# The last tile of a fused recommender kernel: a gram of 104 columns, its dots stored to DRAM and packed from there

### What is the reference?

```python
e = jnp.stack([tbl_0[ids[:, 0]], ..., tbl_25[ids[:, 25]]], axis=1)   # 2048 x 26 x 128
sd = jnp.einsum('bfd,bd->bf', e, r_dense_features)
ss = jnp.einsum('bfd,bgd->bfg', e, e)
pairs = ss[:, iu, ju]                    # triu, k=1
z = jnp.concatenate([r_dense_features, sd, pairs], axis=1)
h = jnp.concatenate([z, r_dense_features], axis=1)      # 2048 x 607
h = jnp.maximum(h @ W_top1 + b_top1, 0.0)               # 512
h = jnp.maximum(h @ W_top2 + b_top2, 0.0)               # 256
y = h @ W_top3
```

### What was edited?

The last tile's features, gram and copies take the form of all other tiles. Its dots are stored to DRAM, one quarter each by SyncE and ScalarE and two quarters by GpSimd; all three queues then wait until all four stores have landed, and the same 11 pieces are read from DRAM in place of SBUF, over the same three queues. The zeroing of the padding columns of `feats[1]` at the start of the kernel is left out.

```diff
-        feats = [sb(f"feats{u}", [P, (BLOCKS * WIDE, P * PAD)[u]]) for u in range(2)]
+        feats = [sb(f"feats{u}", [P, BLOCKS * WIDE]) for u in range(2)]
...
-        def pack_last_piece(eng, piece, done):
+        def store_within(eng, u, j, done):
+            of_j = dots[j:GRAM:PER, j * (NF - 1) * BLOCKS:(j + 1) * (NF - 1) * BLOCKS]
+            eng.dma_start(within[u][:, :, j * BLOCKS:(j + 1) * BLOCKS],
+                          of_j.rearrange("g (f c) -> g f c", c=BLOCKS)).then_inc(done, 16)
+
+        def pack_piece(eng, u, piece, done):
             f, width, g, n, c, row = piece
-            eng.dma_start(z[1][row:row + n * width, c * P:(c + 1) * P],
-                          dots[g:g + n, f * P:(f + width) * P]).then_inc(done, 16)
+            eng.dma_start(z[u][row:row + n * width, c * P:(c + 1) * P], within[u][g - 1:g - 1 + n, f:f + width]) \
+               .then_inc(done, 16)
...
         def pack_last(eng, queue):
             eng.wait_ge(gram_copied_dve, HALVES * TILES + 2)
             eng.wait_ge(gram_copied_act, HALVES * TILES + 2)
+            if queue == "pool":
+                store_within(eng, 1, 2, within_stored_by_pool)
+                store_within(eng, 1, 3, within_stored_by_pool)
+            else:
+                store_within(eng, 1, ("sp", "act").index(queue), within_stored)
+            eng.wait_ge(within_stored, 16 * (PER * (TILES - 1) + 2))
+            eng.wait_ge(within_stored_by_pool, 16 * 2)
             for piece in last_pieces[queue]:
-                pack_last_piece(eng, piece, (packed_by_pool if queue == "pool" else last_packed)[piece[4]])
+                pack_piece(eng, 1, piece, (packed_by_pool if queue == "pool" else last_packed)[piece[4]])
...
-            dve.memset(feats[1][:, BLOCKS * WIDE:], 0.0).then_inc(setup_done, 1)
...
-                    (copy_gram(copy, h, 0) if there(t + 1) else copy_last_gram(copy, h, (0, 1))) \
-                        .then_inc(gram_copied_dve, 1)
+                    copy_gram(copy, h, 0).then_inc(gram_copied_dve, 1)
...
-                    (copy_gram(copy, h, 1) if there(t + 1) else copy_last_gram(copy, h, (2, 3))) \
-                        .then_inc(gram_copied_act, 1)
+                    copy_gram(copy, h, 1).then_inc(gram_copied_act, 1)
...
-                    if there(t + 1):
-                        at = (h * HALF + c) * WIDE
-                        last = pe.matmul(gp[h % 2][0:GRAM, c * P:c * P + GRAM], feats[u][:, at + PER:at + WIDE],
-                                         feats[u][:, at:at + GRAM], start=True, stop=True)
-                        continue
-                    batch = feats[u][:, :].rearrange("d (b f) -> d b f", f=PAD)
-                    b = (h * HALF + c) * PER
-                    last = pe.matmul(gp[h % 2][0:P - PAD + NF, c * P:c * P + GRAM],
-                                     feats[u][:, b * PAD:(b + PER - 1) * PAD + NF], batch[:, b:b + PER, 0:NF - 1],
-                                     start=True, stop=True)
+                    at = (h * HALF + c) * WIDE
+                    last = pe.matmul(gp[h % 2][0:GRAM, c * P:c * P + GRAM], feats[u][:, at + PER:at + WIDE],
+                                     feats[u][:, at:at + GRAM], start=True, stop=True)
```

More of the change, by code:

```diff
@@ L201, in build @@
         within_stored = sem("within_stored")
+        within_stored_by_pool = sem("within_stored_by_pool")
         packed = [sem(f"packed{u}") for u in range(2)]
@@ L309, in pack @@
                 for j in range(PER):
-                    of_j = dots[j:GRAM:PER, j * (NF - 1) * BLOCKS:(j + 1) * (NF - 1) * BLOCKS]
-                    sp.dma_start(within[u][:, :, j * BLOCKS:(j + 1) * BLOCKS],
-                                 of_j.rearrange("g (f c) -> g f c", c=BLOCKS)).then_inc(within_stored, 16)
+                    store_within(sp, u, j, within_stored)
                 sp.wait_ge(within_stored, 16 * PER * (t + 1))
-                for f, width, g, n, c, row in pieces:
-                    sp.dma_start(z[u][row:row + n * width, c * P:(c + 1) * P],
-                                 within[u][g - 1:g - 1 + n, f:f + width]).then_inc(packed[u], 16)
+                for piece in pieces:
+                    pack_piece(sp, u, piece, packed[u])
             def pair(k):
@@ L366, in copy_gram, with copy_features @@
             return copy(dst[:, :, :, at:at + HALF // 2], src.rearrange("p c (f j) -> p f j c", j=PER))
[L368 to L376, removed]
-            if there(t + 1):
[L378 to L381, removed]
+        def copy_features(copy, u, src, fs):
+            dst = feats[u][:, :].rearrange("d (c f j) -> d f j c", f=NF, j=PER)
+            src = src.rearrange("d f (j c) -> d f j c", j=PER)
             for at, f, n, step in progressions(fs):
@@ L425, in _ @@
             copy(row_of32[:, :], row_of[:, :]).then_inc(setup_done, 1)
-            dve.wait_ge(setup_done, 3)
+            dve.wait_ge(setup_done, 2)
             make_onehot(0, 0)
@@ L530, in _ @@
             act.sem_inc(gram_copied_act, 2)
-            act.wait_ge(setup_done, 3)
+            act.wait_ge(setup_done, 2)
             def copy(dst, src):
@@ L538, in empty_cold @@
                 act.wait_ge(tp_ready[b], turn + 1)
-                copy_features(copy, 2 * k + u, u, tp[b][:, :].rearrange("d (f b) -> d f b", b=P), COLD_GROUPS[i]) \
+                copy_features(copy, u, tp[b][:, :].rearrange("d (f b) -> d f b", b=P), COLD_GROUPS[i]) \
                     .then_inc(tp_copied[b], 1)
@@ L545, in empty_hot @@
                 for u in range(2):
-                    last = copy_features(copy, 2 * k + u, u, tp[b][:, :].rearrange("d (f u b) -> d u f b", u=2, b=P)[:, u],
+                    last = copy_features(copy, u, tp[b][:, :].rearrange("d (f u b) -> d u f b", u=2, b=P)[:, u],
                                          HOT_PAIRS[i])
@@ L559, in place_dense @@
             def place_dense(u, t):
-                copy_features(copy, t, u, dense[:, bass.ds(t * P, P)].rearrange("d (f b) -> d f b", f=1), (0,)) \
+                copy_features(copy, u, dense[:, bass.ds(t * P, P)].rearrange("d (f b) -> d f b", f=1), (0,)) \
                     .then_inc(dense_placed, 1)
@@ L716, in _ @@
             pe.wait_ge(ident_ready, 2)
-            pe.wait_ge(setup_done, 3)
+            pe.wait_ge(setup_done, 2)
             def layer1(u, t):
```

### Where does the old version spend its time?

One profiled execution on the slowest core, in us unless ns is written; L12 is line 12 of the kernel. 1 busy time (PEld: TensorE's weight loads), 2 busy tenths in 40 slices (PEclk: granted clock), 3 DMA queues, 4 the chain that ended last, 5 costly groups with the idle time before them and its releaser, 6 DMA issues.

```text
span 399.1 us, 8457 instructions
## 1 busy us (share of the span) xinstructions
PE 361.3 (91%) x3202; PEld 354.2 (89%) x3202; DVE 252.7 (63%) x437; ACT 176.7 (44%) x327; POOL 282.3 (71%) x298
## 2 busy tenths in 40 slices
PE   0667849998999999999999989999899989999997
PEld 0666839898989999999999989999899989999996
DVE  4998172971889177944888186935788185933172
ACT  2454342244732564425634463436534363426440
POOL 5788777777777777777777777777777777777110
PEclk9998977999999999999999999999999999999999
DMA  6996642434434533452443442452442442422300
GB/s 206 278 248 213 219 85 72 97 91 134 90 79 97 165 78 85 97 155 67 98 96 77 154 88 69 101 166 51 101 92 72 160 87 72 102 58 54 69 22 6
DMA packets 62235, 43.40 MB, mean 109 GB/s; under 512 B 48578, under 2 KB 54688, under 8 KB 61320
## 3 DMA queue, kind: packets, MB, share of 16 engines
q1 hardware_dynamic: 52730, 24.15, 24.3%
q0 software_dynamic: 9312, 18.92, 17.9%
q10 hardware_dynamic: 174, 0.07, 0.1%
HBM read 37.72 MB, written 5.20 MB: 108 GB/s over the span
## 4 chain that ended last, share of the span: by engine, by line
PE 61%; POOL 14%; DVE 9%; issue 6%; DMA 5%; SPq 3%; ACT 1%; POOLq 0%; DVEq 0%
PE tp L636 24%; POOL rows L343 14%; PE gp L666 14%; PE h1p L683 7%; DVE onehot L413 7%; PE tp L647 5%; PE h2p L693 5%; PE h1p L681 2%; DMA rows<-in_tbl,idx 2%; SPq L315 2%; DVE table_part L468 2%; PE gp L671 2%; DMA within<-dots 1%; DMA hot_ids<-in_hot_ids 1%; PE gp L778 1%
## 5 line engine op out<-in xcount | busy, mean ns | idle before, releaser
L343 POOL DMA_INDIRECT rows<-in_tbl,idx x288 | 279.8, 971 | 89.6 <-issue 85.6
L413 DVE TENSOR_SCALAR onehot<-hot_ids,row_of 125x516 fp32r<-125x516 int32 x272 | 180.7, 742 | 3.3 <-DMA hot_ids<-in_hot_ids 2.4
L534 ACT ACTIVATE feats<-tp 128x256 f32<-128x256 f32 (+2 forms) x176 | 110.2, 761 | 122.4 <-PE tp L636 103.7
L636 PE MATMUL tp<-onehot,table_part 125*128 125x256 f32 x1088 | 141.9, 290 | 19.1 <-DVE table_part L468 18.3
L636 PEld LDWEIGHTS tp<-onehot,table_part 125*128 125x128 f32 x1088 | 135.8, 196 | 20.9 <-issue 18.9
L666 PE MATMUL gp<-feats 128*104 128x104 f32 x960 | 95.9, 260 | 4.5 <-ACT feats L534 3.4
L666 PEld LDWEIGHTS gp<-feats 128*104 128x104 f32 x960 | 92.5, 175 | 6.1 <-issue 5.5
L366 DVE COPY dots<-gp 104x416 f32<-104x416 f32 x60 | 35.4, 590 | 75.1 <-PE gp L666 72.5
L534 ACT ACTIVATE dots<-gp 104x416 f32<-104x416 f32 (+1 forms) x68 | 36.0, 530 | 56.4 <-PE gp L666 49.6
L647 PE MATMUL tp<-ident,rows 128*128 128x128 f32 x288 | 45.4, 277 | 10.0 <-DMA rows<-in_tbl,idx 7.7
L683 PE MATMUL h1p<-z,w1z 126*128 126x128 f32 x360 | 50.0, 274 | 0.0
(11 more groups left out here) (43 smaller groups left out, 77.2 us busy)
## 6 DMA issues: line engine op xcount, KB each, us to landing
hot_ids<-in_hot_ids SPq DMA_DIRECT2D x7, 1038.0 KB, 5.9
within<-dots SPq DMA_DIRECT2D x60, 84.5 KB
rows<-in_tbl,idx POOLq DMA_INDIRECT x288
rows<-in_tbl SPq DMA_DIRECT2D x2, 448.0 KB
dots<-in_tbl SPq DMA_DIRECT2D x2, 448.0 KB
hot_ids<-in_hot_ids SPq DMA_DIRECT2D x1, 778.5 KB, 8.6
w1z<-in_W_pairs SPq DMA_DIRECT2D x1, 768.0 KB, 13.9
dense<-in_dense_by_tile SPq DMA_DIRECT2D x1, 640.0 KB, 4.3
```

Source lines behind the costliest of these rows:

```text
L343: pool.indirect_dma_start(rows[u][:, row_at[f] * D:(row_at[f] + 1) * D], None, io[f"tbl_{f - 1}"][:, :], bass.IndirectOffsetOnAxis(idx[u][ ...
L413: made = dve.tensor_scalar(to, found, row_of32[0:K, c:c + 1], None, ALU.is_equal)
L534: return act.activation(dst, src, ACT.Copy)
L636: last = pe.matmul(tp[b][:, m * 2 * P:(m + 1) * 2 * P], part[:, rows_at:rows_at + D], onehot[v][:, hots:hots + 2 * P], start=c == 0 and n ...
```

### What were the times without the change?

| what | value |
|---|---|
| median of three runs | 399.93 us (399.71 to 400.87) |
| the profiled execution's own time | 400.95 us |
| its span | 399.1 us |
| TensorE matmul busy | 361.3 us (91%) |
| VectorE busy | 252.7 us (63%) |
| ScalarE busy | 176.7 us (44%) |
| GpSimd busy | 282.3 us (71%) |
| granted TensorE clock, mean | 0.979 |

### What was predicted before the run?

TensorE's unbroken chain was taken to bound the end, with chunk 0 of the last tile later by a DRAM round trip: 399.9 + 3.9 (chunk 0) + 1 (clock) = 404.8 us, 8 times in 10 between 402.3 and 408.5.

### Did it help?

Slower: a run takes 1.1% more time than it did.

| | before | after |
|---|---|---|
| median of 7 runs | 400.87 us (399.71 to 401.49) | 405.29 us (402.77 to 406.34) |
| ratio, 95% interval | | 1.011 (1.0081 to 1.014) |
| the profiled execution's own time | 400.95 us | 406.34 us |
| its span | 399.1 us | 404.5 us |

The changed kernel is 4.4 us slower by the medians, 5.4 us in the two profiled executions. Its runs also spread over 3.6 us, those of the kernel before over 1.8 us.

What follows compares the result with a forecast made beforehand.

Steps and rivals of the forecast that it cites:

- What bounds the end: At the last tile TensorE is the chain without a wait, packing just covered by layer 1 of tile 14; 8 us follow.
- The saving ahead: Before the last tile's stores: ordinary gram 0.8 us earlier, ordinary copy of a half some 0.7 us more; stores start near 384.1.
- The round trip: Last tile's dots to DRAM and back: stores landed at about 390, read some 3 us, chunk 0 at 392.9, plus 3.9 us.
- The clock: TensorE idles 4 to 5 us near the end; if its clock falls to 1.2 GHz, part of the tail slows, counted 1 us.
- Nothing from the memset: At the kernel's start, the memset left out lies beside loads and gives nothing.

### Why was the prediction right in its sum, and wrong in two of its terms?

The main cause of the loss is a new serial leg: the last tile's dots are stored to DRAM, and every read waits until all four stores have landed. That takes 5.1 us from the last copy, and TensorE has only 4.4 us of other work left at that point (383.57 to 387.98), with another 2.5 us for the read still to come. It runs dry for 3.20 us. This costs twice: TensorE takes up the last tile's chunk 0 2.2 us later than before (391.18 for 388.98), and it then works at 1.2 GHz for some 6 us, which costs 2.9 us in the profiled execution; another 0.3 us is the slower start of a group of products after any wait (1.16 us in place of 0.89, with the clock at 1.00). With the stores and their wait left out, and all else of the change kept, the kernel took 400.17 us against 400.95 for the kernel before. With TensorE kept busy in the gap by four wide products that nobody reads, and the stores left alone, it took 403.54 us against 400.62, and in the traces nothing but the clock's fall was gone: the span went from 404.5 to 401.6 us with chunk 0 at the same 391.2. So of the 4.4 us by which the medians differ, about 2.9 (403.54 less 400.62) are the longer way and the rest, some 1.5, the clock. This split is rough: the interval of that run (2.0 to 3.8 us over the kernel before) and that of the changed kernel (3.2 to 5.6) overlap, so the clock's share is shown by the traces and not by the medians.

The prediction was 404.8 us. Its sum started from 399.9 us, the median of three runs; the seven runs gave 400.87. So what is to be compared is what it added: 4.9 us, against 4.4 us by the medians and 5.4 us in the traced executions.

- **What bounds the end** was right: TensorE goes from the last gram (377.40 us) to chunk 0 (388.98) without a wait, the packing from SBUF is covered by layer 1 of the tile before, and all 8 us behind chunk 0 move along. Ahead of that gram the chain before does pass through ScalarE, for 1.15 us, and it does so in the changed kernel too.
- **The saving ahead** was put at 1.5 us, 0.8 by the gram and 0.7 by the copies. Counted from the start of the gram the copies end after 6.50 us in place of 8.17, so 1.7 us. In the run without the store leg 0.8 us of it reached the end. The prediction counted the short runs of the stores only as GpSimd's time to issue them, not in how long they take to land. From the last copy to the last landing, runs of 128 bytes took 5.1 us and runs of 3 KB and more only 3.6 us, and the kernel before with nothing changed but that its last dots go through DRAM in such long runs was as slow as the changed kernel (405.51 and 405.29 us). The Trainium skill, "DMA: Bandwidth & Descriptors", Specifications, asks for at least 512 bytes per transfer for full rate. The traces agree in direction: 114 GB/s at a busy share of 0.75 from 385 to 388 us with the short runs, 139 GB/s at 0.58 from 385.5 to 388 us with the long ones.
- **The round trip** was mis-sized: the step was that GpSimd needs 1 to 2.5 us for each of its two stores because they have hundreds of runs, so that all has landed at about 390. It issued each in 0.83 us, and all had landed at 388.66. The stores also started 0.5 us sooner than forecast (383.57 for 384.1), and the read took 2.5 us where 3 had been taken from SyncE's spacing. Chunk 0 was 2.2 us late and not 3.9.
- **The clock** was mis-sized the other way: the mechanism was named, from a stretch near 55 us where it fell to 0.53 and 0.50 after 0.90 us of work in 5, but 1 us was counted. In the profiled execution it cost 2.9 us, since the first 6 of the 11 us behind the wait ran at the lower level. The two errors have opposite signs, 3.9 + 1 predicted against 2.2 + 0.3 + 2.9 measured in the trace, and it is luck that they are of nearly the same size and that 404.8 us lay so near 405.29. The Trainium skill, "TensorE: Matmul & The Clock Gate", Part 1, says that the throttled state is the default and that activity releases it; the trace agrees, with 0.50 reached during the idle time and a mean of 0.89 only from 397 to 399 us.
- **Nothing from the memset** left out at the start was right as far as the chain tells: the first one-hots start at 5.92 us after the change and at 5.86 us before it, both behind the load of the ids.

Whether the clock falls in every execution is open. Runs of the changed kernel spread over 3.6 us, from 402.77 to 406.34 us, little more than the 2.9 us that the fall costs; with the gap filled the spread was 1.2 us. With the padded gram of the kernel before and its dots sent through DRAM, one execution that kept the clock after 2.76 us of idle time took 403.27 us, while the other runs of it went up to 406.66. This suggests that the clock falls in some executions and not, or later, in others, but only one execution of each kernel was traced. Of the others there is the mean granted clock. The quickest run of the changed kernel (402.77 us) had 0.987, like the three traced executions whose wait left the clock at 1.00; its other six had 0.970 to 0.983. The mean doesn't tell where the clock fell, though: the kernel before was traced at 0.979 with a clock of 1.00 in its last 22 us, since between 20 and 70 us it fell for longer than in the changed kernel's trace (a mean of 0.66 against 0.77 from 55 to 70 us).

### What carries over to other kernels?

Price a new wait of TensorE near the end twice: the lateness itself, and the work behind it at 1.2 GHz if the clock falls meanwhile, which here was the larger of the two in the traced execution. A round trip that is free in the steady state, where two tiles of work cover it, has to be counted leg by leg on the last tile against the work that is left, here 7.6 us of legs (383.57 to 391.14) against 4.4 us of work. A layout that makes the compute cheaper may make the store of its result slower by as much: compare both before taking the gain.

### What did the runs show of the hardware?

- A fetch of instructions is a DMA packet among others, and extra work for TensorE can move it. With 28 instructions added, a 16 KB fetch fell at 389 to 390 us in place of 394 to 396 us and held one DMA engine for about 1 us, and the transfer of z then on its way landed after 3.85 us in place of 2.41. With the same filler in 8 instructions the fetch fell at 392 to 394 us, behind that transfer, which landed after 2.49 us. That the fetch caused the delay is the likeliest reading, from one trace of each.
- GpSimd's time to issue a transfer hardly depended on its size, and somewhat on its runs: 0.60 us for pieces of 3 to 12 KB, 0.56 us for a store of 78 KB in runs of 3 KB, 0.83 us for one of 84.5 KB in runs of 128 bytes.
- An idle time of 3.20 us let TensorE's clock fall to 1.2 GHz in one traced execution, and one of 2.76 us left it at 2.4 GHz in another.
